# First stage of a graph layer: three buffers of pairs in place of two, three chunks loaded first, the weights of queries and keys loaded later

## The chip, the core and the metric

One core of a Trainium2 chip runs the whole layer as one program. TensorE (PE) multiplies, VectorE (DVE), ScalarE (ACT) and GpSimd (POOL) work element by element, and SyncE (SP) issues most DMAs. POOL issues the indirect ones. The metric is the device time of one execution in microseconds; lower is better.

## What is computed

```python
xn = _layernorm(x, axis=-1)                       # x: 6250 x 512
x = x + gnn(xn, edges, W1, b1, W2, b2) + mix(xn, w_qkv, w_proj, b_proj)
...
agg = jax.ops.segment_sum(x[src], dst, num_segments=N_NODES)   # 100000 edges, dst sorted
h = jax.nn.relu((x + agg) @ W1 + b1)
...
q = jax.nn.softmax(q, axis=-1)                    # q, k, v = xn @ w_qkv, 8 heads
k = jax.nn.softmax(jax.nn.elu(k) + 1.0, axis=-2)
...
x = x + ffn(_layernorm(x))                        # shared FFN and two routed expert banks
```

## The kernel before

The 6250 rows of x are 49 tiles of 128 rows by 512 columns and stay in SBUF (`agg`, in the tensor `arena`). The rest works in a second SBUF tensor, `work`, whose parts are reused from stage to stage.

The first stage normalises x and writes it to DRAM as pairs. A pair is the float16 value of a number (high) and the float16 of what is left (low); the gathers of the edge sum read such rows of `xn_pair` (1024 float16 a row). The 49 tiles go in nine chunks of 3, 4, 7, 7, 7, 7, 7, 5 and 2 tiles (`CHUNKS`, numbered 0 to 8). For each chunk:

- SP loads it (`x_load`, L448).
- DVE takes its statistics (`stats`: L1366 of each tile, then L1371). POOL turns them into a scale and a shift (`scale_of`: L693, L694, L696, L699).
- ACT normalises in place (`normed`, L831) and writes the high halves into a buffer (`high`, recorded under the helper's line L824).
- The low halves are written by DVE (`low`, L1376). In chunks 2 to 5 POOL writes the first four tiles (L705) and DVE the other three.
- SP stores the buffer (`pairs_store`, L474).

There are two buffers of seven tiles, used in turn, so `high(c)` waits until chunk c-2 has been stored (`pair_stored`). Each engine runs its own fixed program. SP issues, in this order: chunks 0 and 1 of x, the edge lists, `wq_sb` and `wk_sb` (1 MB each), the other seven chunks of x, two tables of edge windows (L468), the nine stores. All of these go into one hardware queue.

Between the chunks the edges are planned (`plan`, L1441 to L1487): DVE computes from the edge lists, PE turns the result, POOL fetches some windows again from the stored tables (L715, it waits for `tables_stored` after `scale_of(4)` and before `low(3)`), and ACT and DVE copy the result into `edge_src` and `edge_node`.

PE's main work begins once ACT, behind its last `high(8)`, has copied the first turned tile (`xn_t`). Tiles 0 to 2 get their queries and keys (L1023); from tile 3 on, matmuls on gathered rows (`segment`, L1102) lie between. POOL's gathers (L724) and SP's reloads of pairs (`pair_load`, L498) wait for all nine stores. `rows`, where the gathers land, lies over the two buffers; its last part is zeroed by DVE (L1500) before the gathers of the eighth window, since a gather skips a padded index and leaves there what was there.

Of the kernel before, what the change touches and what calls it, by code (L numbers as in the profile page):

```python
# [28 lines left out]
F16 = mybir.dt.float16  # L29
I32 = mybir.dt.int32  # L30
# [34 lines left out]
RING = 8  # L65
# [72 lines left out]
def gps_layer(nc, x, src, dst, w1, b1, w2, b2, w_qkv, w_proj, b_proj, wr_sp, br_sp, wr_fq, br_fq,  # L138
              ws1, bs1, ws2, bs2, w1_sp, b1_sp, w2_sp, b2_sp, w1_fq, b1_fq, w2_fq, b2_fq, out):
    with ExitStack() as ctx:  # L140
# [3 lines left out]
        def sem(name):  # L144
            return ctx.enter_context(nc.semaphore(name))
# [36 lines left out]
        wq_sb = part(arena, AGG, [KC, D])  # L182
        wk_sb = part(arena, AGG + KC * D, [KC, D])
# [26 lines left out]
        head = sb("head", [P, 3, HEADS], F32)  # L210


        pairs_out = part(work, 0, [2 * CHUNK * 2 * D], F16)
        stats6 = part(work, 7168, [CHUNK, 6])

        pw = 7232
        dst_w = part(arena, AGG + 2 * KC * D, [WSLOTS, WIN], I32)
        src_w = part(arena, AGG + 2 * KC * D + 1024, [WSLOTS, WIN], I32)
        local = part(arena, AGG + 2 * KC * D + 2048, [WSLOTS, WIN])
        off_tile = part(arena, AGG + 2 * KC * D + 3072, [WSLOTS, WIN])  # L220
        x_dst = part(work, pw + 0, [WIN], I32)
        x_src = part(work, pw + 256, [WIN], I32)
        x_local = part(work, pw + 512, [WIN])
        x_off = part(work, pw + 768, [WIN])
        reach = part(work, pw + 1024, [WSLOTS, TILES])
        below = part(work, pw + 1224, [WSLOTS, TILES])
        bounds = part(work, pw + 1424, [TILES])
        tile_no = part(work, pw + 1476, [WSLOTS])
        minus_first = part(work, pw + 1480, [WSLOTS])
        agg_off = part(work, pw + 1484, [WSLOTS])  # L230
        x_none = part(work, pw + 1488, [1])
        x_idx = part(work, pw + 1490, [1], I32)
        x_minus = part(work, pw + 1492, [1])
        x_win = part(work, pw + 1494, [1])
# [97 lines left out]
        plan_own = sem("plan_own")  # L332
        below_summed, at_summed = sem("below_summed"), sem("at_summed")
        win_in, edge_turned, edge_ready = sem("win_in"), sem("edge_turned"), sem("edge_ready")
        rows_set = sem("rows_set")
        tail_zeroed, x_landed = sem("tail_zeroed"), [sem(f"x_landed{c}") for c in range(LAST + 1)]
        bn_own, rs_own, shift_ready = sem("bn_own"), sem("rs_own"), sem("shift_ready")
        xn_done, hi_done, lo_done = sem("xn_done"), sem("hi_done"), sem("lo_done")
        pair_stored = [sem(f"pair_stored{k}") for k in range(2)]
        wq_landed, wk_landed, wv_landed, zeros_stored = (  # L340
            sem("wq_landed"), sem("wk_landed"), sem("wv_landed"), sem("zeros_stored"))
        pair_landed, xn_ready = [sem(f"pair_landed{k}") for k in range(PAIR_BUFS)], sem("xn_ready")
# [40 lines left out]
        pool_mark, act_mark, dve_mark, sp_mark = sem("pool_mark"), sem("act_mark"), sem("dve_mark"), sem("sp_mark")  # L383

        LOWS = [sum(2 if 2 <= c < LAST - 2 else 1 for c in range(k + 1)) for k in range(LAST + 1)]
        STORED = [16 * len(range(k, LAST + 1, 2)) for k in range(2)]

        def pair_of(c):

            n = CHUNKS[c][1] - CHUNKS[c][0]  # L390
            at = c % 2 * (CHUNK * 2 * D)
            return pairs_out[:, at:at + n * 2 * D].rearrange("p (t h d) -> p t h d", t=n, h=2)

        def rows_in(c):
# [25 lines left out]
        def weight_tiles(w):  # L420
            return w.rearrange("(c p) n -> p c n", p=P)
# [11 lines left out]
        def _(sp):  # L433
# [12 lines left out]
            def x_load(c):  # L446
                t0, t1 = CHUNKS[c][0], min(CHUNKS[c][1], TILES - 1)
                sp.dma_start(agg_tiles[:, t0:t1, :],  # L448
                             x[t0 * P:t1 * P, :].rearrange("(t p) d -> p t d", p=P)).then_inc(x_landed[c], 16)

            x_load(0)
            x_load(1)
            sp.wait_ge(pads_set, 2)
            for to, of in ((dst_w, dst), (src_w, src)):
                flat = to.rearrange("p a b -> p (a b)")
                sp.dma_start(flat[0:EVEN, :], of[0:EVEN * WROW].rearrange("(p e) -> p e", e=WROW)).then_inc(ends_in, 16)
                for p in range(EVEN, WPARTS):
                    n = min(WROW, EDGES - p * WROW)
                    sp.dma_start(flat[p:p + 1, 0:n], of[p * WROW:p * WROW + n].unsqueeze(0)).then_inc(ends_in, 16)
            sp.dma_start(wq_sb, weight_tiles(w_qkv)[:, :, 0:D]).then_inc(wq_landed, 16)  # L460
            sp.dma_start(wk_sb, weight_tiles(w_qkv)[:, :, D:2 * D]).then_inc(wk_landed, 16)
            for c in range(2, LAST + 1):
                x_load(c)
            sp.wait_ge(tail_zeroed, 1)
            sp.dma_start(agg_tiles[0:TAIL, TILES - 1, :], x[(TILES - 1) * P:N, :]).then_inc(x_landed[LAST], 16)
# [4 lines left out]
            def pairs_store(c):  # L470

                t0, t1 = CHUNKS[c]
                sp.wait_ge(lo_done, LOWS[c])
                sp.dma_start(xn_pair[rows_of(t0, t1 - t0), :].rearrange("(t p) d -> p t d", p=P),  # L474
                             pair_of(c).rearrange("p t h d -> p t (h d)")).then_inc(pair_stored[c % 2], 16)

            def q_store(n):
                sp.wait_ge(q_exp, n + 1)
# [5 lines left out]

            for c in range(LAST + 1):
                pairs_store(c)

            def col(v, c):
                return v.rearrange("(c p) -> p c", c=c)
# [9 lines left out]
                             ).then_inc(pair_landed[m % PAIR_BUFS], 16)  # L499

            sp.wait_ge(edge_ready, 8)
            for k in range(2):
                sp.wait_ge(pair_stored[k], STORED[k])
            for m in range(PAIR_BUFS):
                pair_load(m)
# [155 lines left out]
        def _(pool):  # L661
# [64 lines left out]
                                        bounds_check=last_node, oob_is_err=False).then_inc(landed, 16)  # L726

            pool.wait_ge(edge_ready, 8)
            for k in range(2):
                pool.wait_ge(pair_stored[k], STORED[k])  # L730
            def rows_gather(w):
                if w >= RING:
                    pool.wait_ge(seg_done, w - RING + 1)
                for h in range(2):
                    s = 2 * (w % RING) + h
                    gather(rows[:, s, :], edge_src[:, w, h:h + 1], row_in[s])

            for w in range(RING - 1):
                rows_gather(w)
            pool.wait_ge(rows_set, 1)  # L740
            for w in range(RING - 1, WROWS + RING):
                rows_gather(w)

            for t in range(TILES):
# [77 lines left out]
        def _(act):  # L822
# [10 lines left out]

            def high(c):
                act.wait_ge(xn_done, CHUNKS[c][1])
                if c >= 2:
                    act.wait_ge(pair_stored[c % 2], 16 * (c // 2))
                copy(pair_of(c)[:, :, 0, :], rows_in(c)).then_inc(hi_done, 1)

            def k_exponent(n):  # L840
# [510 lines left out]
        def _(dve):  # L1351
# [528 lines left out]
```

## Time and profile before

| | us |
|---|---|
| median of 3 runs | 2383.25 (2379.67 to 2387.22) |
| the profiled execution, its time | 2389.36 |
| the profiled execution, its span | 2387.6 |
| PE busy in it | 2206.0 (92%) |
| DVE, POOL, ACT busy in it | 1381.6, 1397.9, 590.6 |
| last store of pairs landed, after the span's start | 109.07 |

The time of the profiled execution is 6.1 us above the median and 1.8 us above its own span. In the first fortieth of the span (59.7 us) PE is hardly busy, in the second 2 tenths, and from then on nine tenths for most of the way, with a gap around 1700 us. The first stage is short against the whole; what it takes is nearly all time without PE.

### The profile page before, as it was taken

How to read it: one execution, taken by the hardware profiler on the slowest of the kernel's cores; microseconds unless marked ns; L12 is line 12 of the kernel's file. 1: busy time of each engine (PE TensorE's matmuls, PEld its weight loads, DVE VectorE, ACT ScalarE, POOL GpSimd, SP SyncE). 2: the span in 40 equal slices, each digit the busy share in tenths (PEclk: the TensorE clock that was granted, in tenths of full speed). 3: DMA queues.
4: the chain of work that ended last, by engine and by line, in shares of the span. 5: the costliest groups of instructions: out<-in, count | busy, mean ns of one | idle time of the engine just before them, and what ended most of it. 6: DMA issues, size and time to landing. Idle time of an engine off the chain costs nothing.

```text
span 2387.6 us, 37239 instructions
## 1 busy us (share of the span) xinstructions
PE 2206.0 (92%) x10448; PEld 1349.1 (57%) x10449; DVE 1381.6 (58%) x2613; ACT 590.6 (25%) x1414; POOL 1397.9 (59%) x1360
## 2 busy tenths in 40 slices
PE   0299999999999999999989999999499989999998
PEld 0044444444444444444467777777377766776776
DVE  6656666666777776666645555554644445554554
ACT  3722222222111111111222222222122223332332
POOL 2767777777777777777742222220278735554554
PEclk9999999999999999999999999999699999999999
DMA  8688888888888878888754444444377577665664
GB/s 307 229 288 268 266 264 269 253 263 251 259 273 270 283 249 287 267 257 267 228 160 137 124 144 136 130 133 157 95 251 269 212 238 242 217 188 166 198 193 140
DMA packets 235053, 526.90 MB, mean 221 GB/s; under 512 B 45398, under 2 KB 54102, under 8 KB 234672
## 3 DMA queue, kind: packets, MB, share of 16 engines
q0 software_dynamic: 96416, 282.22, 38.5%
q1 hardware_dynamic: 138512, 243.14, 30.1%
q8 instruction: 63, 1.03, 0.2%
q14 instruction: 62, 0.51, 0.1%
HBM read 409.20 MB, written 149.76 MB: 234 GB/s over the span
## 4 chain that ended last, share of the span: by engine, by line
PE 85%; DMA 4%; DVE 4%; POOL 3%; issue 3%; ACT 1%; DVEq 0%; SPq 0%; POOLq 0%; ACTq 0%
PE bank L1023 58%; PE bank L1102 15%; PE bank L1017 6%; PE bank L1144 6%; POOL work L724 2%; DMA edge_node<-base_rows,work 2%; DMA arena<-in_x_dram 1%; ACT work L824 1%; POOL work L705 0%; ACT arena L831 0%; DVE work L1366 0%; DMA arena<-in_L_ffn_b_fq_dram 0%; DMA work<-xn_pair,edge_src 0%; DMA work<-in_L_ffn_br_fq_dram 0%; DMA xn_pair<-work 0%
## 5 line engine op out<-in xcount | busy, mean ns | idle before, releaser
L724 POOL DMA_INDIRECT work<-xn_pair,edge_src x882 | 929.4, 1054 | 286.7 <-issue 244.1
L1023 PE MATMUL bank<-arena,work 128*128 128x512 f32 (+1 forms) x2016 | 924.3, 597 | 24.0 <-ACT work L824 24.0
L1023 PEld LDWEIGHTS bank<-arena,work 128*128 128x128 f32 x2016 | 367.8, 191 | 392.8 <-issue 338.3
L1023 PE MATMUL bank<-work 128*128 128x128 f32 (+1 forms) x3164 | 456.8, 296 | 18.1 <-DVE work L1820 9.3
L1023 PEld LDWEIGHTS bank<-work 128*128 128x128 f32 x3164 | 401.9, 195 | 123.3 <-issue 119.0
L1403 DVE TENSOR_TENSOR arena<-bank,arena 128x512 f32 x392 | 270.3, 690 | 309.0 <-PE bank L1102 295.8
L1102 PE MATMUL bank<-work 128*128 128x512 f16 x1764 | 437.7, 379 | 11.8 <-issue 10.1
L824 ACT ACTIVATE work<-bank 128x512 f32<-128x512 f32 x410 | 239.5, 597 | 534.4 <-PE bank L1017 524.1
L1102 PEld LDWEIGHTS bank<-work 128*128 128x128 f16 x1764 | 171.5, 100 | 254.6 <-issue 127.4
L1017 PE MATMUL bank<-ident,work 128*128 128x128 f32 x1436 | 217.8, 275 | 32.7 <-DVE work L1764 17.1
L1017 PEld LDWEIGHTS bank<-ident,work 128*128 128x128 f32 x1436 | 176.1, 143 | 89.0 <-issue 51.5
L751 POOL TENSOR_TENSOR work<-work,minus_half 128x1 f32<-128x1 f32 x49 | 27.3, 557 | 334.7 <-DVE work L1651 334.7
L1023 PE MATMUL bank<-work,arena 128*128 128x128 f32 x1600 | 186.9, 275 | 0.8 <-ACT work L824 0.8
L1023 PEld LDWEIGHTS bank<-work,arena 128*128 128x128 f32 x1600 | 182.8, 192 | 1.6 <-issue 1.5
L1391 DVE TENSOR_TENSOR work<-node,edge_node 128x256 f16<-128x256 f16 x441 | 182.8, 416 | 0.0
L1144 PE MATMUL bank<-work 128*128 128x512 f32 x392 | 176.3, 592 | 0.3 <-ACT work L878 0.3
L980 ACT ACTIVATE work<-bank,work 128x128 f32<-128x128 f32 x224 | 70.2, 364 | 296.1 <-PE bank L1023 293.1
L767 POOL DMA_INDIRECT slot_x<-work x98 | 100.0, 1020 | 70.1 <-DVE work L1764 49.1
L1144 PEld LDWEIGHTS bank<-work 128*128 128x128 f32 x392 | 74.4, 190 | 78.0 <-issue 70.3
L798 POOL DMA_INDIRECT half_rows<-work x56 | 59.7, 1066 | 93.8 <-DVE work L1813 82.4
L798 POOL DMA_INDIRECT out_dram<-work x56 | 58.8, 1050 | 87.8 <-DVE work L1813 84.1
L856 ACT ACTIVATE work<-work 128x512 f32<-128x512 f32 x49 | 30.9, 630 | 316.7 <-DVE work L1429 316.7
(170 smaller groups left out, 1559.6 us busy)
## 6 DMA issues: line engine op xcount, KB each, us to landing
slot_x<-work SPq DMA_DIRECT2D x56, 515.0 KB, 5.1
work<-slot_x SPq DMA_DIRECT2D x112, 257.5 KB
work<-xn_pair SPq DMA_DIRECT2D x95, 256.0 KB, 4.9
work<-xn_pair,edge_src POOLq DMA_INDIRECT x882, 4.6
q_rows<-work SPq DMA_DIRECT2D x49, 256.0 KB, 3.8
k_rows<-work SPq DMA_DIRECT2D x49, 256.0 KB, 3.6
work<-k_rows SPq DMA_DIRECT2D x49, 256.0 KB, 4.1
work<-q_rows SPq DMA_DIRECT2D x49, 256.0 KB, 4.4
```

The costliest lines, as they stand in the source:

```text
L724: pool.indirect_dma_start(out=to, out_offset=None, in_=xn_pair[:, :], in_offset=bass.IndirectOffsetOnAxis(ap=index, axis=0), bounds_check= ...
L767: pool.indirect_dma_start(out=slot_x[:, :], out_offset=bass.IndirectOffsetOnAxis(ap=slot_now[:, 2 * k + b:2 * k + b + 1], axis=0), in_=sta ...
L798: pool.indirect_dma_start(out=to[:, :], out_offset=bass.IndirectOffsetOnAxis(ap=token_now[k], axis=0), in_=ye[k % 2], in_offset=None, boun ...
L824: return act.activation(to, of, ACT.Copy, **kw)
L856: act.activation(q_out[n % 2], q_out[n % 2], ACT.Exp).then_inc(q_exp, 1)
L980: act.activation(he_t[k % 2][:, m, :], bank[2 + k % 2][:, m * P:(m + 1) * P], ACT.Gelu, bias=columns[:, bass.ds(at + m, 1)]).then_inc(e_ac ...
L1017: last = pe.transpose(to[:, c * P:(c + 1) * P], tile[:, c * P:(c + 1) * P], ident[:, :])
L1023: last = pe.matmul(to, s, m, start=c == 0, stop=c == len(stationary) - 1)
L1102: last = pe.matmul(to, pick[:, u, h, :], rows[:, 2 * u + h, half * D:(half + 1) * D], start=h + half == 0, stop=h + half == 2)
L1144: last = pe.matmul(bank[c][:, :], k_in[n % K_BUFS][:, c * P:(c + 1) * P], xn_tile[(REST + n) % 2], start=n == 0, stop=True, skip_group_che ...
L1391: dve.tensor_tensor(pick[:, w % RING], repeat(node16[:, :], 2), spread(edge_node[:, w, :], P), ALU.is_equal).then_inc(pick_ready, 1)
L1403: dve.tensor_tensor(to, bank[4 + w % SEG_BANKS][:, :], to, ALU.add).then_inc(seg_added, 1)
```

## The change

There are three buffers of seven tiles (21 tiles, `PAIR_OUT`). Chunks 0 and 1 (3 and 4 tiles) share buffer 0, chunk 2 gets buffer 1, chunk 3 buffer 2, then 4, 5, 6 go to buffers 0, 1, 2, and 7 and 8 (5 and 2 tiles) share buffer 0. `high` waits for a store from chunk 4 on only: chunk 4 for the stores of 0 and 1, 5 for 2, 6 for 3, 7 and 8 for 4. SP loads chunks 0, 1 and 2 ahead of the edge lists, and `wq_sb` and `wk_sb` behind the third store. The small tensors of the plan move to other places of `work`. Since the three buffers cover all of `rows` with finite numbers, the zeroing and POOL's wait for it go; DVE waits for all nine stores before its first work on queries in place of it.

```diff
+PAIR_OUT = 3
+OUT_BUF = (0, 0, 1, 2, 0, 1, 2, 0, 0)
+OUT_TILE = (0, 3, 0, 0, 0, 0, 0, 0, 5)
...
-        pairs_out = part(work, 0, [2 * CHUNK * 2 * D], F16)
+        pairs_out = part(work, 0, [PAIR_OUT * CHUNK * 2 * D], F16)
...
-            at = c % 2 * (CHUNK * 2 * D)
+            at = (OUT_BUF[c] * CHUNK + OUT_TILE[c]) * 2 * D
...
-            x_load(0)
-            x_load(1)
+            for c in range(3):
+                x_load(c)
...
-            sp.dma_start(wq_sb, weight_tiles(w_qkv)[:, :, 0:D]).then_inc(wq_landed, 16)
-            sp.dma_start(wk_sb, weight_tiles(w_qkv)[:, :, D:2 * D]).then_inc(wk_landed, 16)
-            for c in range(2, LAST + 1):
+            for c in range(3, LAST + 1):
                 x_load(c)
...
             for c in range(LAST + 1):
                 pairs_store(c)
+                if c == 2:
+                    sp.dma_start(wq_sb, weight_tiles(w_qkv)[:, :, 0:D]).then_inc(wq_landed, 16)
+                    sp.dma_start(wk_sb, weight_tiles(w_qkv)[:, :, D:2 * D]).then_inc(wk_landed, 16)
...
-            for w in range(RING - 1):
-                rows_gather(w)
-            pool.wait_ge(rows_set, 1)
-            for w in range(RING - 1, WROWS + RING):
+            for w in range(WROWS + RING):
                 rows_gather(w)
...
                 act.wait_ge(xn_done, CHUNKS[c][1])
-                if c >= 2:
-                    act.wait_ge(pair_stored[c % 2], 16 * (c // 2))
+                if c >= 4:
+                    act.wait_ge(pair_stored[OUT_BUF[c]], 16 * OUT_BUF[:4 if c == 4 else 7 if c > 6 else c].count(OUT_BUF[c]))
...
             dve.wait_ge(edge_ready, 8)
-            dve.memset(rows[:, 2 * RING - 2:, :].rearrange("p a b -> p (a b)"), 0.0).then_inc(rows_set, 1)
+            for k in range(PAIR_OUT):
+                dve.wait_ge(pair_stored[k], STORED[k])
```

SP's program from its second load on, before (`work` holds the buffers, `xn_pair` is the table of pairs in DRAM):

```order
L448 DMA arena<-in_x_dram 128x4x512
L456 DMA arena<-in_dst_dram 96x1024 [waits pads_set]
...
L460 DMA arena<-in_L_mix_w_qkv_dram 128x4x512
L461 DMA arena<-in_L_mix_w_qkv_dram 128x4x512
L448 DMA arena<-in_x_dram 128x7x512 x5
...
L468 DMA dst_win<-arena 98x1024 [waits ends_in]
L468 DMA src_win<-arena 98x1024
L474 DMA xn_pair<-work 128x3x1024 [waits lo_done]
L474 DMA xn_pair<-work 128x4x1024 [waits lo_done]
L474 DMA xn_pair<-work 128x7x1024 [waits lo_done] x5
```

and now:

```order
L449 DMA arena<-in_x_dram 128x4x512
L449 DMA arena<-in_x_dram 128x7x512
L457 DMA arena<-in_dst_dram 96x1024 [waits pads_set]
...
L449 DMA arena<-in_x_dram 128x7x512 x4
...
L467 DMA dst_win<-arena 98x1024 [waits ends_in]
L467 DMA src_win<-arena 98x1024
L473 DMA xn_pair<-work 128x3x1024 [waits lo_done]
L473 DMA xn_pair<-work 128x4x1024 [waits lo_done]
L473 DMA xn_pair<-work 128x7x1024 [waits lo_done]
L487 DMA arena<-in_L_mix_w_qkv_dram 128x4x512
L488 DMA arena<-in_L_mix_w_qkv_dram 128x4x512
L473 DMA xn_pair<-work 128x7x1024 [waits lo_done] x4
```

One load of seven tiles moved ahead of the edge lists, and the two weight loads moved from ahead of the other chunks to between the stores of chunks 2 and 3.

ACT's program from `normed(2)` to `high(4)`, before:

```order
L831 ACTIVATE arena<-arena,shift,rstd 128x512 [waits shift_ready]
L831 ACTIVATE arena<-arena,shift,rstd 128x512 x6
L824 ACTIVATE work<-arena 128x7x512 [waits pair_stored0,xn_done]
L831 ACTIVATE arena<-arena,shift,rstd 128x512 [waits shift_ready]
L831 ACTIVATE arena<-arena,shift,rstd 128x512 x6
L824 ACTIVATE work<-arena 128x7x512 [waits pair_stored1,xn_done]
...
L824 ACTIVATE work<-arena 128x7x512 [waits pair_stored0,xn_done]
```

and now:

```order
L830 ACTIVATE arena<-arena,shift,rstd 128x512 [waits shift_ready]
L830 ACTIVATE arena<-arena,shift,rstd 128x512 x6
L823 ACTIVATE work<-arena 128x7x512 [waits xn_done]
L830 ACTIVATE arena<-arena,shift,rstd 128x512 [waits shift_ready]
L830 ACTIVATE arena<-arena,shift,rstd 128x512 x6
L823 ACTIVATE work<-arena 128x7x512 [waits xn_done]
...
L823 ACTIVATE work<-arena 128x7x512 [waits pair_stored0,xn_done]
```

The instructions stand in the same order; the copies of chunks 2 and 3 no longer wait for a store.

DVE's program where the stage ends and the queries begin (`low(7)`, `low(8)`, then the first tile's queries), before:

```order
L1376 TENSOR_TENSOR work<-arena,work 128x5x512 [waits hi_done]
L1376 TENSOR_TENSOR work<-arena,work 128x2x512 [waits hi_done]
L1500 MEMSET work 128x1024 [waits edge_ready]
L1423 TENSOR_REDUCE head<-bank 128x8 [waits q_done,pads_set]
L1429 TENSOR_TENSOR work<-bank,head 128x512 [waits q_top]
L1386 TENSOR_TENSOR work<-work 128x512 [waits pair_landed0]
```

and now:

```order
L1375 TENSOR_TENSOR work<-arena,work 128x5x512 [waits hi_done]
L1375 TENSOR_TENSOR work<-arena,work 128x2x512 [waits hi_done]
L1422 TENSOR_REDUCE head<-bank 128x8 [waits pair_stored2,pads_set,pair_stored1,q_done,pair_stored0,edge_ready]
L1428 TENSOR_TENSOR work<-bank,head 128x512 [waits q_top]
L1385 TENSOR_TENSOR work<-work 128x512 [waits pair_landed0]
```

The zeroing went, and the first reduction of a query tile waits for all stores of pairs.

## Rows read from the trace of the kernel before

**Rows 1.** The page's fourth part: the chain that ended last, shares by engine

```profile
PE 85%; DMA 4%; DVE 4%; POOL 3%; issue 3%; ACT 1%; DVEq 0%; SPq 0%; POOLq 0%; ACTq 0%
```

**Rows 2.** Windows: length, busy time (instructions) of PE, PEld, DVE, ACT, POOL; granted clock, DMA share, GB/s

```profile
10.00:15.00 5.00, 0.00 (x0) 0.00 (x0) 1.76 (x7) 4.95 (x6) 1.73 (x4) 1.00 1.02 330
15.00:20.00 5.00, 0.00 (x0) 0.00 (x0) 0.00 (x0) 4.51 (x5) 0.00 (x0) 1.00 1.05 387
...
54.00:55.00 1.00, 0.00 (x0) 0.00 (x0) 0.00 (x0) 1.00 (x1) 0.00 (x0) 1.00 0.13 51
...
95.00:100.00 5.00, 0.00 (x0) 0.00 (x0) 2.30 (x2) 4.46 (x5) 3.44 (x4) 1.00 0.74 271
...
134.00:500.00 366.00, 366.00 (x1225) 172.41 (x1224) 238.10 (x442) 83.66 (x138) 274.51 (x271) 1.00 0.84 268
```

**Rows 3.** ACT in order of time: start, us, instruction, count, [idle before, what ended it]

```profile
31.74 5.05 ACT L831 ACTIVATE arena<-arena,shift,rstd 128x512 f32<-128x512 f32 x7 [12.20 <-POOL shift L699]
53.83 3.19 ACT L824 ACTIVATE work<-arena 128x3584 f16<-128x3584 f32 x1 [17.05 <-DMA xn_pair<-work]
...
76.84 5.04 ACT L831 ACTIVATE arena<-arena,shift,rstd 128x512 f32<-128x512 f32 x7 [2.17 <-POOL shift L699]
...
85.01 5.03 ACT L831 ACTIVATE arena<-arena,shift,rstd 128x512 f32<-128x512 f32 x7
...
97.51 2.34 ACT L824 ACTIVATE work<-arena 128x2560 f16<-128x2560 f32 x1 [0.54 <-DMA xn_pair<-work]
...
103.74 1.06 ACT L824 ACTIVATE work<-arena 128x1024 f16<-128x1024 f32 x1 [2.48 <-DMA xn_pair<-work]
104.71 0.58 ACT L824 ACTIVATE work<-bank 128x512 f32<-128x512 f32 x1
```

**Rows 4.** DVE in order of time, the same columns

```profile
8.91 2.47 DVE L1366 BATCH_NORM_STATS2 work<-arena 128x6 f32<-128x512 f32 x4 [1.16 <-DMA arena<-in_x_dram]
...
22.52 4.25 DVE L1366 BATCH_NORM_STATS2 work<-arena 128x6 f32<-128x512 f32 x7 [10.73 <-DMA arena<-in_x_dram]
...
113.28 2.77 DVE L1391 TENSOR_TENSOR work<-node,edge_node 128x256 f16<-128x256 f16 x8
116.45 0.69 DVE L1411 SCALAR_TENSOR_TENSOR work<-bank,work 128x512 f32<-128x512 f32 x1 [0.39 <-ACT work L846]
```

**Rows 5.** POOL in order of time, the same columns

```profile
38.69 2.21 POOL L693 TENSOR_SCALAR spread_of<-moments 128x7 f32<-128x7 f32 x1 [6.99 <-DVE moments L1371]
...
42.90 0.20 POOL L699 TENSOR_TENSOR shift<-shift,rstd 128x7 f32<-128x7 f32 x1
57.10 5.65 POOL L705 TENSOR_TENSOR work<-arena,work 128x2048 f16<-128x2048 f32 x1 [14.00 <-ACT work L824]
...
66.05 2.71 POOL L715 DMA_INDIRECT work<-src_win,work  x1 [0.74 <-issue]
...
70.14 4.07 POOL L705 TENSOR_TENSOR work<-arena,work 128x2048 f16<-128x2048 f32 x1
74.29 0.27 POOL L693 TENSOR_SCALAR spread_of<-moments 128x7 f32<-128x7 f32 x1
```

**Rows 6.** DMA issues of the first 130 us: size, median us from issue to landing

```profile
xn_pair<-work SPq DMA_DIRECT2D x1, 1024.0 KB, 14.2
...
xn_pair<-work SPq DMA_DIRECT2D x1, 768.0 KB, 12.3
work<-xn_pair SPq DMA_DIRECT2D x3, 256.0 KB, 4.1
```

**Rows 7.** SP's queue in order of time: start, us from first to last issue, what

```profile
41.46 64.98 SPq L474 DMA_DIRECT2D xn_pair<-work  x9
109.07 1.29 SPq L498 DMA_DIRECT2D work<-xn_pair  x3
```

**Rows 8.** The chain that ended last, from 12 to 110 us: start, us, what

```profile
97.21 6.45 DMA xn_pair<-work
```

**Rows 9.** PE in order of time, columns as in Rows 3

```profile
105.34 5.91 PE L1023 MATMUL bank<-arena,work 128*128 128x512 f32 x8 [20.37 <-ACT work L824]
...
120.93 3.60 PE L1023 MATMUL bank<-arena,work 128*128 128x512 f32 x8
```

More of the change, by code:

```diff
@@ L210, in gps_layer @@
         head = sb("head", [P, 3, HEADS], F32)
-        pairs_out = part(work, 0, [2 * CHUNK * 2 * D], F16)
-        stats6 = part(work, 7168, [CHUNK, 6])
-        pw = 7232
+        pairs_out = part(work, 0, [PAIR_OUT * CHUNK * 2 * D], F16)
+        stats6 = part(work, 11240, [CHUNK, 6])
         dst_w = part(arena, AGG + 2 * KC * D, [WSLOTS, WIN], I32)
@@ L220, in gps_layer @@
         off_tile = part(arena, AGG + 2 * KC * D + 3072, [WSLOTS, WIN])
[L221 to L234, printed above, removed]
+        x_dst = part(work, 15360, [WIN], I32)
+        x_src = part(work, 15616, [WIN], I32)
+        x_local = part(work, 15872, [WIN])
+        x_off = part(work, 16128, [WIN])
+        reach = part(work, 10752, [WSLOTS, TILES])
+        below = part(work, 10952, [WSLOTS, TILES])
+        bounds = part(work, 11152, [TILES])
+        tile_no = part(work, 11204, [WSLOTS])
+        minus_first = part(work, 11208, [WSLOTS])
+        agg_off = part(work, 11212, [WSLOTS])
+        x_none = part(work, 11216, [1])
+        x_idx = part(work, 11218, [1], I32)
+        x_minus = part(work, 11220, [1])
+        x_win = part(work, 11222, [1])
         rows = part(work, 0, [2 * RING, 2 * D], F16)
@@ L334, in gps_layer @@
         win_in, edge_turned, edge_ready = sem("win_in"), sem("edge_turned"), sem("edge_ready")
-        rows_set = sem("rows_set")
         tail_zeroed, x_landed = sem("tail_zeroed"), [sem(f"x_landed{c}") for c in range(LAST + 1)]
@@ L338, in gps_layer @@
         xn_done, hi_done, lo_done = sem("xn_done"), sem("hi_done"), sem("lo_done")
-        pair_stored = [sem(f"pair_stored{k}") for k in range(2)]
+        pair_stored = [sem(f"pair_stored{k}") for k in range(PAIR_OUT)]
         wq_landed, wk_landed, wv_landed, zeros_stored = (
@@ L385, in gps_layer @@
         LOWS = [sum(2 if 2 <= c < LAST - 2 else 1 for c in range(k + 1)) for k in range(LAST + 1)]
-        STORED = [16 * len(range(k, LAST + 1, 2)) for k in range(2)]
+        STORED = [16 * OUT_BUF.count(k) for k in range(PAIR_OUT)]
         def pair_of(c):
             n = CHUNKS[c][1] - CHUNKS[c][0]
-            at = c % 2 * (CHUNK * 2 * D)
+            at = (OUT_BUF[c] * CHUNK + OUT_TILE[c]) * 2 * D
             return pairs_out[:, at:at + n * 2 * D].rearrange("p (t h d) -> p t h d", t=n, h=2)
@@ L474, in pairs_store @@
                 sp.dma_start(xn_pair[rows_of(t0, t1 - t0), :].rearrange("(t p) d -> p t d", p=P),
-                             pair_of(c).rearrange("p t h d -> p t (h d)")).then_inc(pair_stored[c % 2], 16)
+                             pair_of(c).rearrange("p t h d -> p t (h d)")).then_inc(pair_stored[OUT_BUF[c]], 16)
             def q_store(n):
@@ L501, in _ @@
             sp.wait_ge(edge_ready, 8)
-            for k in range(2):
+            for k in range(PAIR_OUT):
                 sp.wait_ge(pair_stored[k], STORED[k])
@@ L728, in _ @@
             pool.wait_ge(edge_ready, 8)
-            for k in range(2):
+            for k in range(PAIR_OUT):
                 pool.wait_ge(pair_stored[k], STORED[k])
@@ L1499, in _ @@
             dve.wait_ge(edge_ready, 8)
-            dve.memset(rows[:, 2 * RING - 2:, :].rearrange("p a b -> p (a b)"), 0.0).then_inc(rows_set, 1)
+            for k in range(PAIR_OUT):
+                dve.wait_ge(pair_stored[k], STORED[k])
             dve.wait_ge(pads_set, 5)
```

## The prediction

> **What bounds the kernel now.** I read the page's chain first: PE holds 85% of it [rows 1]. Then the windows: from 134 to 500 us PE is busy 366.00 of 366 us, but it does nothing of weight before 105.34 us [rows 2, 9]. So what is saved ahead of PE's first query matmul moves all that follows, as long as the engines that feed PE keep their lead. That matmul waited 20.37 us for ACT, whose copy of the first turned tile ended at 104.71 + 0.58 = 105.29 [rows 3, 9]. So ACT's order in time comes next. Its two long waits are 12.20 us for the shift of chunk 2, because DVE got that chunk only at 22.52 [rows 3, 4], and 17.05 us at high(2) for the store of chunk 0, which was issued at 41.46 behind all loads and took 12.3 us to land [rows 3, 6, 7]. Behind high(2) ACT is nearly dense: 51.46 us from 53.83 to 105.29, with waits of 2.17, 0.54 and 2.48, so 46.3 us of work [rows 3].
>
> **Chunk 2 earlier.** Chunk 1 landed at 8.91 and chunk 2 at 22.52, 13.6 us later [rows 4]. A chunk of 7 tiles is 1.835 MB, 4.7 us at the 387 GB/s of the loads [rows 2]. The remaining 8.9 us went to the edge lists (0.8 MB) and the weights (2.1 MB), at the 330 GB/s of 10 to 15 us [rows 2]: 2.5 and 6.4 us. Now chunk 2 follows chunk 1: it lands at 13.7, 8.8 us sooner. DVE and POOL were idle ahead of its statistics, so normed(2) goes from 31.74 to 22.9, and ends at 28.0 instead of 36.8 [rows 3]. The edge lists land at 16.2, while the plan, behind stats(2) and low(0), wants them at 20.2, 8.8 us before its old place; they are covered by 4 us.
>
> **The wait of high(2) goes.** It starts at 28.0 in place of 53.83: 25.8 us. What is late next has to be followed through ACT's 46.3 us.
>
> - normed(3) needs the shift of chunk 3, which was ready at 42.90 + 0.20 = 43.1 [rows 5]. DVE and POOL had no store to wait for up to there, and chunk 3 lands at 20.9, before DVE is ready for it at about 25. So that is 43.1 - 8.8 = 34.3. ACT ends high(2) at 31.1: a new wait of 3.2 us. Before, this was hidden under the wait for the store.
> - high(3) waits for nothing and, with the copies of `edge_src`, ends at 43.8; normed(4) at 48.9. The shift of chunk 4 comes from POOL: low(2) from 34.3 for 4.07 us, then the four steps of scale_of, 2.5 us (74.29 to 76.8 for a chunk of seven) [rows 3, 5], so 40.9: covered. The 5.65 us of low(2) before are 4.07 plus the time that DVE's low held POOL up [rows 5]; DVE now reaches its low(2) at about 41, after POOL.
> - high(4) needs the stores of chunks 0 and 1. These landed at 41.5 + 12.3 = 53.8 and about 55.7 [rows 6, 7]. All bytes ahead of them in the queue are the same but for the weights, so they land 6.4 us sooner, the second at 49.3: 0.4 us of waiting. Had the weights cost 5.4 us (2.1 MB at 387 GB/s), it would be 1.4.
> - POOL, free at 40.9, waits for the window tables, which no row dates. They lie just ahead of store 0 in the same queue. Its 0.79 MB are 2.0 us, so they landed at about 51.8, now 45.4. That is nearest to a row (53.83). The ends: not before POOL is ready, 40.9; not after store 0, 47.4. Then the two indirect fetches, 4.1 us (66.05 to 70.14), low(3) 4.07 and scale_of 2.5 [rows 5]: the shift of chunk 5 at 56.1. ACT has ended high(4) at 52.4: a new wait of 3.6 us, between 0 and 5.6.
> - high(5) needs store 2: its copy ends at about 43, it follows store 1 in the queue and lands at 51 to 54. ACT wants it at 61. Covered.
> - From normed(5) on the pace before was 8.17 us a chunk (76.84 to 85.01), with POOL just keeping up [rows 3]. I keep it.
> - high(6) needs store 3, now behind the weights. Its lows end at 53.7. The queue is through with store 2 at 50.8, with the weights at 57.2, with store 3 at 62.2. Two of the 16 DMA engines ran about 3.3 us late before (51 GB/s at a share of 0.13 from 52 to 55.5) [rows 2], so 65.5 at worst. ACT wants it at 69.3: 3.8 us of cover. Store 4 (at most 70.5) is wanted at 76.1.
> - The waits of 0.54 and 2.48 us at high(7) and high(8) go, since chunks 7 and 8 now wait for store 4.
>
> The sum for ACT: 25.8 + (2.17 + 0.54 + 2.48) - (3.2 + 0.4 + 3.6) = 23.8 us, so PE starts at about 81.5 instead of 105.34. The weights are there at 57 to 61; they have 20 us of cover.
>
> A rule of the Trainium skill speaks here: page "DMA: Bandwidth & Descriptors", section "Queues, rings and completion order", says that an engine's semaphore increment lands only after all earlier writes of that DMA engine. By it the store of chunk 3 can't be reported before both weight loads are through on the slowest engine, the later of my two times; without it the earlier one holds. The 12.3 us of store 0 agree with it. The sum is 23.8 either way, but a queue that is slower than I take it to be costs ACT at once under the rule, which raises the chance of the second case below.
>
> **The end of the stage.** The lead of the stores shrinks. Store 6 took 6.45 us from the end of its low [rows 8]. Now high(6) ends at 72.3, low(6) at 76.3, store 6 lands at 82.8. The last 1.84 MB (chunks 7 and 8) are ready at 82.5 and took 5.3 us behind store 6 before (103.7 to 109.07) [rows 3, 7]: 88.1. That is 21.0 us sooner, not 23.8. Three parties wait for it:
>
> - DVE's new wait. PE's first queries end 6 us after its start (5.91 for 8 records) [rows 9], at 87.5. DVE reduces at 88.2, 0.7 us late.
> - Behind it on DVE stand unpair(0), which needs a reload of 4.1 us [rows 6] issued at 88.1 and so at 92.3, eight matches of 2.77 us, and the finish of the first keys (116.45 + 0.69) [rows 4]. With everything 23.8 us sooner the last would end at 93.3; it now ends at 96.6. PE's second keys, which need it, stood at about 121.1 [rows 9], now 97.3. Covered, by 0.7 us.
> - The gathers start at 88.9 and PE's first segment at 133.77 - 23.8 = 110. Covered by far. The zeroing of 0.91 us was no one's wait.
>
> After that nothing is different. **The sum**: 2387.6 - 23.8 = 2363.8 of span, 2365.6 of the profiled time. The profiled execution lies 6.1 us above the median of three, so I take the saving off the median: 2383.25 - 23.8 = 2359.5.
>
> **Rivals.**
>
> 1. *The forecast*: 2359.5, from 2356 (tables at 40.9, 3.6 us more) to 2361.5 (tables at 47.4). 0.62.
> 2. *The queue takes over*: the stores go on at the 271 GB/s of 95 to 100 us [rows 2] instead of 366. The last four stores (5.5 MB) then take 20.3 instead of 15 us, the stage ends 5.3 us later, of which 0.7 is covered, and through the reload and DVE's order it holds up PE's second keys: 23.8 - 4.6 = 19.2, 2364. For it: the new stage moves the same 29 MB in 20 us less. Against it: the 271 is a mean over idle moments, and loads ran at 387. With ACT held at high(6) as well it may be 2368. 0.22.
> 3. *Only the buffers count*: chunk 2 lands no sooner, because three loads in a row fill the queue ahead of the edge lists and the plan holds the rest. Then 8.8 us are lost: gain 15.0, 2368. Against it: before, 4.6 MB were issued by 6.2 us without a hold-up, and the first three chunks and the lists are 4.4 MB. 0.06.
> 4. *More*: POOL and the port are less in the way than before since DVE's lows meet POOL's less often; 2.2 us of L693 at chunk 3 [rows 5] would be 0.3. Gain 26 to 28, 2356. 0.06.
> 5. *Slower*: PE's rate. Its first 8 records took 5.91 us where 8 later ones take 3.60 [rows 9], with the granted clock at 1.00 in every window shown [rows 2]. A record that runs at half the rate costs 0.45 us more. If PE, after its new idle stretch, stayed at the half rate for long, then from 23.8 / 0.45 = 53 such records on, a little over three tiles of queries and keys, the change loses. With 80 it would be 2383.25 - 23.8 + 36 = 2395.5. Against it: the idle stretch ahead gets no longer, and after 20 us of idling the loss was 2.3 us, some five records' worth. 0.04.
>
> **The numbers.** 0.3% is 7.1 us, about what a measurement of this kernel can tell from no change. Cases 1 to 4 all lie beyond it (0.96). From that I take 0.03 for a mixture of 2 and 3 that ends near 2377 and leave 0.93 for faster, 0.03 same, 0.04 slower. The median before scatters by 4 us to each side; with the ends 2356 and 2368 of the cases and 3 us of scatter below, one above, the range is 2353 to 2369.
>
> **What would show it.** Right: stats(2) at 13.7; high(2) at 28 with no wait; normed(3) after 3 us of waiting for POOL's shift; normed(5) after 3 to 4 us of the same; no wait of ACT for a store beyond 0.5 us; ACT's last copy ending at 81 to 82; the last store at 88; PE's second keys not waiting for DVE. Wrong: a wait of high(5) to high(8) for a store (case 2), stats(2) still beyond 20 (case 3), PE idle after its start for longer than before, or clearly more than 5.9 us for its first 8 records (case 5).

## The result and the profile after

| | before | after |
|---|---|---|
| median, us | 2384.08 (2379.67 to 2387.22, 4 runs) | 2360.54 (2357.76 to 2362.78, 4 runs) |
| ratio, 95% interval | | 0.9905 (0.9886 to 0.9924) |
| span of the profiled execution, us | 2387.6 | 2361.1 |
| PE busy in it, us | 2206.0 | 2206.1 |
| ACT's last copy of the stage ends, us | 105.29 | 82.19 |
| last store of pairs landed, us | 109.07 | 88.52 |
| PE's first segment starts, us | 133.77 | 110.81 |

The change saves 23.5 us by the medians. PE does the same 2206 us of work and starts it 23 us sooner. The page's chain gives PE 88% of the span, where it was 85% [rows 1]:

```profile
PE 88%; DMA 3%; DVE 3%; issue 2%; POOL 2%; ACT 1%; SPq 0%; DVEq 0%; POOLq 0%; ACTq 0%
```

ACT in order of time, the rows that answer to [rows 3]:

```profile
22.93 5.05 ACT L830 ACTIVATE arena<-arena,shift,rstd 128x512 f32<-128x512 f32 x7 [3.34 <-POOL shift L701]
28.02 3.19 ACT L823 ACTIVATE work<-arena 128x3584 f16<-128x3584 f32 x1
34.53 5.04 ACT L830 ACTIVATE arena<-arena,shift,rstd 128x512 f32<-128x512 f32 x7 [3.33 <-POOL shift L701]
...
50.90 3.19 ACT L823 ACTIVATE work<-arena 128x3584 f16<-128x3584 f32 x1 [1.84 <-DMA xn_pair<-work]
56.70 5.04 ACT L830 ACTIVATE arena<-arena,shift,rstd 128x512 f32<-128x512 f32 x7 [2.62 <-POOL shift L701]
...
64.88 5.03 ACT L830 ACTIVATE arena<-arena,shift,rstd 128x512 f32<-128x512 f32 x7
...
81.61 0.58 ACT L823 ACTIVATE work<-bank 128x512 f32<-128x512 f32 x1
```

Read it from the top. normed(2) starts 8.8 us sooner, and high(2) at 28.02 has no bracket: the 17.05 us of waiting are gone. Three smaller waits have come up behind it: 3.33 us for POOL's shift of chunk 3, 1.84 us for a store and 2.62 us for the shift of chunk 5. They had been covered before: ACT was late anyway. From 56.70 to 64.88 the pace is 8.18 us a chunk, and no later copy waits.

DVE, then POOL, in order of time; these answer to [rows 4] and [rows 5]:

```profile
13.90 4.25 DVE L1365 BATCH_NORM_STATS2 work<-arena 128x6 f32<-128x512 f32 x7 [2.33 <-DMA arena<-in_x_dram]
...
88.54 0.69 DVE L1422 TENSOR_REDUCE head<-bank 128x8 f32<-128x512 f32 x1 [5.34 <-DMA xn_pair<-work]
...
91.22 0.69 DVE L1385 TENSOR_TENSOR work<-work 128x512 f32<-128x512 f16 x1 [1.26 <-DMA work<-xn_pair]
...
94.50 0.69 DVE L1410 SCALAR_TENSOR_TENSOR work<-bank,work 128x512 f32<-128x512 f32 x1
```

```profile
46.75 1.26 POOL L717 DMA_INDIRECT work<-src_win,work  x1 [4.04 <-DMA src_win<-arena]
48.32 1.65 POOL L717 DMA_INDIRECT work<-dst_win,work  x1 [0.30 <-issue]
50.00 4.08 POOL L707 TENSOR_TENSOR work<-arena,work 128x2048 f16<-128x2048 f32 x1
```

Chunk 2 lands at 13.90 instead of 22.52. POOL stands idle for 4.04 us until the tables of windows have landed; this is the source of the 2.62 us on ACT (fetch_late below takes them away). DVE's first reduction now waits for the last store.

PE in order of time, for [rows 9]:

```profile
82.24 6.05 PE L1022 MATMUL bank<-arena,work 128*128 128x512 f32 x8 [17.41 <-ACT work L823]
88.14 0.60 PE L1016 MATMUL bank<-ident,arena 128*128 128x128 f32 x4
88.57 3.60 PE L1022 MATMUL bank<-arena,work 128*128 128x512 f32 x8
94.00 3.70 PE L1022 MATMUL bank<-arena,work 128*128 128x512 f32 x8 [1.83 <-ACT work L823]
97.54 0.60 PE L1016 MATMUL bank<-ident,arena 128*128 128x128 f32 x4
97.98 3.60 PE L1022 MATMUL bank<-arena,work 128*128 128x512 f32 x8
```

PE's order behind its start is that of before, moved by 23.1 us. DVE's new wait ended at 88.54 and PE's first queries at 82.24 + 6.05 = 88.29, so the wait cost 0.25 us on DVE and nothing on PE.

**Beyond the stage.** The spans differ by 26.5 us, 3.5 more than the first segment. Of these, 3.2 us are in one group of PE's instructions, the idle time before the segment matmuls. The groups by line, before and after:

```profile
L1102 PE MATMUL bank<-work 128*128 128x512 f16 x1764 | 437.7, 379 | 11.8 <-issue 10.1 <-DVE arena L1403 1.0 <-DMA work<-xn_pair,edge_src 0.7
```

```profile
L1101 PE MATMUL bank<-work 128*128 128x512 f16 x1764 | 438.2, 380 | 8.2 <-issue 6.9 <-DVE arena L1402 1.0
```

The part called issue was 10.1 before and 6.9 after. Over the ten runs below it took values from 3.5 to 9.4 with unchanged work in that stage, and 3.5 for the changed kernel itself in its second profile. The 10.1 of before lies just above these values and comes from a single profile. I take it for scatter, which is likely and not shown; the medians agree with it (23.5 against 23.0 at the first segment).

On the zeroing that went: up to 1650 us of the run before, the 882 gathers of 128 rows moved 205.0 MB, which is what the 100000 edges take at 2 KB each (204.8) and not 112896 rows (231.2). So the padded indices moved nothing, and what the gathers leave untouched is what the buffers held.

### The profile page after: what moved, and what is told of

The parts are those of the page before. It is cut to its first block, busy times and chain, and to the rows that moved or that the text cites. A ratio compares the mean times of both kernels' runs of the same rounds, so it can differ in the third digit from the quotient of the medians.

```text
span 2361.1 us, 37240 instructions
## 1 busy us (share of the span) xinstructions
PE 2206.1 (93%) x10448; PEld 1350.9 (57%) x10449; DVE 1382.7 (59%) x2612; ACT 590.1 (25%) x1414; POOL 1386.1 (59%) x1360
## 4 chain that ended last, share of the span: by engine, by line
PE 88%; DMA 3%; DVE 3%; issue 2%; POOL 2%; ACT 1%; SPq 0%; DVEq 0%; POOLq 0%; ACTq 0%
PE bank L1022 60%; PE bank L1101 15%; PE bank L1143 7%; PE bank L1016 6%; DMA edge_node<-base_rows,work 1%; DMA work<-q_rows 1%; ACT arena L830 1%; ACT work L823 1%; DMA arena<-in_x_dram 1%; POOL work L726 0%; POOL work L707 0%; DVE work L1365 0%; DMA arena<-in_L_ffn_b_fq_dram 0%; DMA work<-xn_pair,edge_src 0%; POOL rstd L698 0%
## 5 line engine op out<-in xcount | busy, mean ns | idle before, releaser
L797 POOL DMA_INDIRECT half_rows<-work x56 | 58.4, 1044 | 96.6 <-DVE work L1813 89.0
L797 POOL DMA_INDIRECT out_dram<-work x56 | 58.2, 1040 | 88.5 <-DVE work L1813 84.8
```

Source lines behind the costliest of these rows:

```text
L797: pool.indirect_dma_start(out=to[:, :], out_offset=bass.IndirectOffsetOnAxis(ap=token_now[k], axis=0), in_=ye[k % 2], in_offset=None, boun ...
```

## The experiments

The theory: the stage is a chain of ACT, POOL and DVE in which the weights' 2.1 MB delayed first chunk 2, then the tables and the first stores; the third buffer takes the store out of the chain; the queue itself has room. The main rivals: the queue is the limit; the order of loads is worth nothing; PE's rate at its start. Each kernel was compared with the kernel before on the same chip.

| kernel | ACT's last copy ends | first segment | median, us | ratio, 95% interval |
|---|---|---|---|---|
| changed | 82.19 | 110.81 | 2360.54 | 0.9905 (0.9886 to 0.9924) |
| buffers_only | 88.47 | 117.56 | 2368.57 | 0.9932 (0.9911 to 0.9954) |
| order_only | 99.93 | 127.73 | 2375.96 | 0.9978 (0.9966 to 0.9989) |
| weights_before_tables | 87.03 | 115.05 | 2365.16 | 0.9929 (0.9905 to 0.9953) |
| weights_twice | 82.86 | 111.95 | 2360.79 | 0.9912 (0.9889 to 0.9935) |
| fetch_late | 79.96 | 108.02 | 2361.67 | 0.9918 (0.9892 to 0.9945) |
| warm_pe | 82.42 | 110.95 | 2360.69 | 0.9912 (0.9879 to 0.9946) |
| warm_wait_late | 82.02 | 108.29 | 2359.21 | 0.9908 (0.9875 to 0.9942) |
| fetch_late_warm | 79.83 | 107.79 | 2357.28 | 0.9898 (0.9866 to 0.9930) |
| fetch_late_warm17 | 80.06 | 106.33 | 2357.58 | 0.9892 (0.9873 to 0.9911) |
| changed_again | 82.02 | 111.28 | 2359.55 | 0.9901 (0.9882 to 0.9921) |

A median of this kernel is good to some 2 or 3 us. ACT's moments in the trace repeat to some tenths (82.19 and 82.02 in the two profiles of the changed kernel), PE's first segment to about half a us (110.81 and 111.28). So small steps are judged by the moments, with one profile of each kernel.

### The parts alone

buffers_only keeps the three buffers and takes back the order:

```diff
-            for c in range(3):
+            for c in range(2):
                 x_load(c)
...
+            sp.dma_start(wq_sb, ...); sp.dma_start(wk_sb, ...)
-            for c in range(3, LAST + 1):
+            for c in range(2, LAST + 1):
                 x_load(c)
...
-                if c == 2:
-                    sp.dma_start(wq_sb, ...); sp.dma_start(wk_sb, ...)
```

> Three buffers, but SP's order of before: chunks 0 and 1, edge lists, both weights, then chunks 2 to 8. Theory (the chain of ACT and POOL, with the tables of windows as its second gate): chunk 2 again at 22.5 us, high(2) at 36.8 without a wait, tables 6.4 us later than in the changed kernel (46.7 there), so the shift of chunk 5 at 63 and PE's first queries at 88.6 against 82.24. Gain 16.7 us, about 2367. Rival A (the order of the loads is worth nothing, since stores and not loads were waited for): gain 23, 2360.5. Rival B (all of the 8.8 us of chunk 2 are lost): PE's first queries at 91, 2369.

ACT's last copy ended at 88.47, and PE started at 88.52, where the theory had it; the time was 2368.57. ACT, POOL and DVE in order of time:

```profile
36.68 3.19 ACT L822 ACTIVATE work<-arena 128x3584 f16<-128x3584 f32 x1
...
62.98 5.04 ACT L829 ACTIVATE arena<-arena,shift,rstd 128x512 f32<-128x512 f32 x7 [2.04 <-POOL shift L700]
```

```profile
52.27 1.26 POOL L716 DMA_INDIRECT work<-src_win,work  x1 [0.90 <-DMA src_win<-arena]
...
54.91 4.07 POOL L706 TENSOR_TENSOR work<-arena,work 128x2048 f16<-128x2048 f32 x1
59.06 1.66 POOL L694 TENSOR_SCALAR spread_of<-moments 128x7 f32<-128x7 f32 x1
```

```profile
55.99 4.61 DVE L1374 TENSOR_TENSOR work<-arena,work 128x1536 f16<-128x1536 f32 x1
```

high(2) runs at 36.68 without a wait, as said. The fetches start at 52.27 against 46.75, so the weights delay the tables by 5.5 us. The 6.3 us at ACT's end are these 5.5, less 0.6 since the second fetch took 1.04 instead of 1.65, plus 1.4 since L694 took 1.66 (0.27 in the changed kernel) while a low of DVE was ending, from 55.99 to 60.60. The theory had 6.4 us from the tables alone; that the sum came out at 6.3 is luck. Rival A (no loss) falls. Rival B lies near in time, but its way does not hold, as the third experiment shows.

order_only puts the new order on the two buffers of before:

```diff
-            x_load(0)
-            x_load(1)
+            for c in range(3):
+                x_load(c)
...
-            sp.dma_start(wq_sb, ...); sp.dma_start(wk_sb, ...)
...
                 pairs_store(c)
+                if c == 2:
+                    sp.dma_start(wq_sb, ...); sp.dma_start(wk_sb, ...)
```

> Two buffers as before, but the new order of loads and the weights behind the third store. Theory: high(2) still waits for the store of chunk 0, which now lands at 44.5 us instead of 53.8; behind it the pace of before. PE's first queries at 96, gain 9.3 us, about 2375. Rival (the order alone frees the queue, so buffers hardly matter): high(2) waits for less than 5 us, gain of 15 or more, 2368 or less.

The gain was 5.4 us at ACT's end, not 9.3. ACT in order of time:

```profile
22.93 5.05 ACT L832 ACTIVATE arena<-arena,shift,rstd 128x512 f32<-128x512 f32 x7 [3.36 <-POOL shift L700]
48.50 3.19 ACT L825 ACTIVATE work<-arena 128x3584 f16<-128x3584 f32 x1 [20.52 <-DMA xn_pair<-work]
```

The store of chunk 0 landed at 48.4, 5.4 us sooner than the 53.8 of before. ACT was at the wait 8.8 us earlier and only waited longer. My 44.5 came from the changed kernel's issue list, where that store shows 8.4 us from issue to landing. There the stores of chunks 0 and 1 share one semaphore, so a count of 16 can be reached by increments of both, and I take it that the row is no landing time. Here each has its own and the same store shows 12.2, as it showed 12.3 before. The issue rows of the two kernels, changed first:

```profile
xn_pair<-work SPq DMA_DIRECT2D x1, 768.0 KB, 8.4
```

```profile
xn_pair<-work SPq DMA_DIRECT2D x1, 768.0 KB, 12.2
```

The kernel itself waits for the sum of both, 32, and is not touched by this. From the buffers alone ACT's end moves 16.8 us, from the order alone 5.4, from both 23.1. So they add up to within 1 us.

### What the weights' place costs

weights_before_tables leaves chunk 2 early and puts the weights behind the last load of a whole chunk:

```diff
             for c in range(3, LAST + 1):
                 x_load(c)
+            sp.dma_start(wq_sb, ...); sp.dma_start(wk_sb, ...)
...
-                if c == 2:
-                    sp.dma_start(wq_sb, ...); sp.dma_start(wk_sb, ...)
```

> The changed kernel with the two weight loads behind the last load of a whole chunk, ahead of the tables of windows and of the stores. Chunk 2 stays early. Theory: what the weights cost is the date of the tables, so this is as late as three buffers with the old order: tables at 53, shift of chunk 5 at 63, PE's first queries at 88.6, gain 16.7 us, 2367. Rival (the early chunk 2 is what the new order brings): PE's first queries at 83, 2361.

ACT in order of time:

```profile
27.98 3.19 ACT L822 ACTIVATE work<-arena 128x3584 f16<-128x3584 f32 x1
...
56.39 3.19 ACT L822 ACTIVATE work<-arena 128x3584 f16<-128x3584 f32 x1 [7.36 <-DMA xn_pair<-work]
61.55 5.04 ACT L829 ACTIVATE arena<-arena,shift,rstd 128x512 f32<-128x512 f32 x7 [1.97 <-POOL shift L700]
```

high(2) runs at 27.98, as early as in the changed kernel, and yet ACT's last copy ends at 87.03, 4.8 us later than there and only 1.4 sooner than in buffers_only (36.68 and 88.47). Those 8.7 us at the front are lost again at high(4), which waits 7.36 us for the stores, and at POOL's fetch, which starts at 52.22. The 1.4 us are DVE's low, which was done earlier here (POOL's next step took 0.27 instead of 1.66). So the early chunk 2 by itself brings next to nothing; what the weights pushed back was the tables and the first stores.

weights_twice asks how much room the queue has:

```diff
                 if c == 2:
                     sp.dma_start(wq_sb, ...); sp.dma_start(wk_sb, ...)
+                    sp.dma_start(half_rows[0:D, :]..., weight_tiles(w_qkv)[:, :, 0:D]).then_inc(extra_copied, 16)
+                    sp.dma_start(half_rows[D:2 * D, :]..., weight_tiles(w_qkv)[:, :, D:2 * D]).then_inc(extra_copied, 16)
```

> The changed kernel with another 2.1 MB in the queue right behind the weights (the same bytes copied within DRAM to rows that are overwritten later). Theory: the store of chunk 3 has some 7 us of cover, so it lands at 68 to 69 us and high(6), at 69.9, waits for less than 1 us; the last store lands at 88.5 to 90. Within 1.5 us of the changed kernel, 2360 to 2362. Rival (the queue is the limit of the new stage): all that follows moves by the 5.4 to 6.4 us of the extra bytes, 2366.

```profile
70.61 3.19 ACT L827 ACTIVATE work<-arena 128x3584 f16<-128x3584 f32 x1 [0.88 <-DMA xn_pair<-work]
...
82.28 0.58 ACT L827 ACTIVATE work<-bank 128x512 f32<-128x512 f32 x1
```

The issue rows of the store of chunk 3, changed kernel first:

```profile
xn_pair<-work SPq DMA_DIRECT2D x1, 1792.0 KB, 11.4
```

```profile
xn_pair<-work SPq DMA_DIRECT2D x1, 1792.0 KB, 15.3
```

It was issued at 54.11 and 55.22, so it landed at 65.5 in the changed kernel, 4.4 us before high(6), and 5.0 us later here. ACT's row shows high(6) waiting 0.88 us for it. ACT's last copy ended 0.67 us later, the last store at 89.2 instead of 88.5. Another 2.1 MB at this place costs 0.7 us at ACT, not 5 or 6. The first segment came 1.1 us later, 0.5 of it because PE's first 8 records took 6.52 us instead of 6.05. The queue is not the limit of the new stage, but the cover of that store is used up by twice the bytes of the weights.

### The waits that came up

fetch_late takes POOL's wait for the tables out of ACT's way:

```diff
+            low(3)
+            scale_of(5)
             pool.wait_ge(tables_stored, 32)
...
-            for c in range(5, LAST):
+            for c in range(6, LAST):
                 low(c - 2)
                 scale_of(c)
```

> The changed kernel, with POOL doing low(3) and scale_of(5) ahead of the two indirect fetches instead of behind them. Theory (POOL's wait for the tables is what keeps ACT idle 2.62 us before normed(5)): low(3) starts at 43 instead of 50.00, the wait of normed(5) goes, ACT's last copy ends at 79.6 instead of 82.19, all later moments 2.6 us sooner, 2358. Rival (the fetch is needed soon, and the extra windows then come late): DVE waits for them, normed(7) is late by what was saved, 2360.5 or more.

```profile
54.11 5.03 ACT L832 ACTIVATE arena<-arena,shift,rstd 128x512 f32<-128x512 f32 x7
...
62.63 5.04 ACT L832 ACTIVATE arena<-arena,shift,rstd 128x512 f32<-128x512 f32 x7 [0.27 <-POOL shift L701]
```

normed(5) starts at 54.11 with no wait, and PE's first segment came at 108.02, 2.8 us sooner. DVE then waited 3.8 us for the extra windows, which cost ACT only 0.27 us. By the moments the theory holds. The median, 2361.67, shows nothing of it; 2.8 us are inside its scatter.

The next three ask about PE's start. warm_pe fills PE's idle time with 16 matmuls whose result is overwritten:

```diff
+                if n == 0:
+                    for _ in range(16):
+                        pe.matmul(bank[1][:, :], ident[:, :], agg_tile(0), start=True, stop=True)
                 queries(n)
```

> The changed kernel with 16 extra matmuls (identity by a tile of x, into the bank of the first queries, overwritten by them) ahead of PE's first queries, in its idle time from 65 to 82 us. Theory of the slow start (PE's first 8 records take 6.05 us because it has idled): they take 3.6 us, the queries are done at 85.9. But DVE may only reduce them once all pairs are stored, at 88.5, so of the 2.4 us won less than 1.5 reaches PE's first segment (110.81 before). Rival (the slow records have another cause, as the granted level, which stood at 0.50 there): they stay at 6 us and nothing moves.

```profile
82.47 3.70 PE L1022 MATMUL bank<-arena,work 128*128 128x512 f32 x8 [1.74 <-ACT work L823]
...
92.47 5.36 PE L1022 MATMUL bank<-arena,work 128*128 128x512 f32 x8 [2.43 <-ACT work L823]
```

A record is one entry of the trace; the 16 extra matmuls left 32 of them, two each. The first 8 of the queries took 3.70 us, so it was the idling ahead of them that made the start slow. The granted clock alone can't have been it: it stood at 1.00 here, but also in changed_again, where the first 8 records took 6.69 us behind 17.41 us of idling:

```profile
80.00:85.00 5.00, 2.92 (x4) 1.37 (x5) 3.03 (x2) 1.99 (x3) 0.00 (x0) 1.00 0.99 364
```

But the first segment did not move (110.95). DVE could reduce only at 88.70, when the last store had landed, so PE idled 2.43 us before its second queries, and those were slow instead: 5.36 us.

warm_wait_late also moves DVE's wait for the stores behind the first tile's reduction and subtraction:

```diff
-            for k in range(PAIR_OUT):
-                dve.wait_ge(pair_stored[k], STORED[k])
...
                 keys_queries(n)
                 if n == 0:
+                    for k in range(PAIR_OUT):
+                        dve.wait_ge(pair_stored[k], STORED[k])
                     unpair(0)
```

> The same extra matmuls, and DVE's wait for the stores of pairs moved behind the first tile's reduction and subtraction, ahead of its first reload. Theory (DVE's new wait is covered by PE's slow start and by nothing else): DVE reduces at 86 instead of 88.5 and PE's first segment comes 2.0 to 2.4 us sooner than 110.81. Rival (what follows waits for the reload of pairs anyway): no more than with the wait in its place.

The first segment came at 108.29, 2.5 us sooner than in the changed kernel. DVE reduced at 85.91. So the new wait is free only as long as PE starts slowly.

fetch_late_warm joins the three, with 13 extra matmuls:

> All three: fetches behind scale_of(5), 13 extra matmuls, DVE's wait behind the subtraction. Theory: 2.6 + 2.2 us sooner than the changed kernel, first segment at 106, 2356. Rival (the last stores, at 86 then, and the reload set the time): first segment at 108 or later.

The first segment came at 107.79: the late fetch worked, the warm start did not. ACT's copy ended at 79.83 and the extra matmuls at 76.3:

```profile
62.20 14.06 PE L1084 MATMUL bank<-arena,ident 128*128 128x512 f32 x26
79.88 5.40 PE L1024 MATMUL bank<-arena,work 128*128 128x512 f32 x8 [3.62 <-ACT work L825]
```

Behind 3.62 us of idling the records were slow again. fetch_late_warm17 has 17 extra matmuls:

> As fetch_late_warm, with 17 extra matmuls instead of 13, so that PE idles for about 1 us instead of 3.62 us ahead of its first queries. Theory (the idle stretch right ahead decides: 8 records took 3.70 us behind 1.63 to 1.83 us of idling, 5.36 to 5.40 behind 2.43 and 3.62): they take 3.7 us, first segment at 106.0, 2355. Rival (any idling at this place costs the start): 5.4 us again, first segment at 107.8.

```profile
62.43 17.55 PE L1084 MATMUL bank<-arena,ident 128*128 128x512 f32 x34
80.11 3.70 PE L1024 MATMUL bank<-arena,work 128*128 128x512 f32 x8
...
89.52 3.70 PE L1024 MATMUL bank<-arena,work 128*128 128x512 f32 x8 [1.83 <-ACT work L825]
```

The extra matmuls ended at 79.98, 0.13 us ahead of the queries. The records were fast, and the first segment came at 106.33. Beside it ran the changed kernel once more:

> The changed kernel once more, beside the one before it on the same chip, to compare them. Theory: first segment at 110.8, 2360.5 with a scatter of 2.5 us to each side; 4.8 us above the kernel beside it. Rival (a difference of this size in the first stage is lost in the scatter of the rest): less than 2 us above it.

Its first segment stood at 111.28, 4.95 us later, but its median only 1.97 us higher (2359.55 against 2357.58, ranges 2354.05 to 2365.71 and 2353.67 to 2361.08). In the two profiles, the spans are 2357.4 and 2356.7, and the group of segment matmuls gave back much of it: its issue part was 3.5 us in the changed kernel and 9.4 in the other. So the rival (lost in the scatter) can't be turned down by the medians. That these edits save 5 us of the first stage is shown by the moments; that the whole is faster by it is not shown.

## Why the prediction was right, point by point

The mechanism was right: the long wait went, smaller ones came up under it where it said, and PE's work moved by what ACT gained. Some sizes were off, and one of its signs missed: it wanted no wait of ACT for a store beyond 0.5 us, and high(4) waited 1.84. The median came out at 2360.54 where 2359.5 was said. That is closer than a median of this kernel is good for, and several small errors cancelled on the way, so the last microsecond is luck.

- **Chunk 2 earlier.** Said 13.7, was 13.90; normed(2) 22.9 and 22.93.
- **The split of the 8.9 us** between lists and weights (2.5 and 6.4) **was mis-sized.** Where the weights stand ahead of stores and tables they cost 5.4 to 5.5 us: store 0 at 48.4 against 53.8, the fetches at 52.27 against 46.75. That is the other bound I gave, 2.1 MB at 387 GB/s. So the lists took some 3.5 us of the 8.9. The slow stretch at the start goes with them: in the changed kernel the window from 15 to 20 us moved 336 GB/s with no weights in it.

```profile
15.00:20.00 5.00, 0.00 (x0) 0.00 (x0) 4.96 (x14) 4.56 (x5) 1.14 (x1) 1.00 1.03 336
20.00:25.00 5.00, 2.19 (x16) 1.59 (x16) 4.79 (x13) 2.07 (x3) 2.66 (x4) 1.00 1.05 387
```

- **high(4)**: from this follow most of its wait of 1.84 us (0.4 said, 1.4 for the bound) and of the delay of the tables, fetched at 46.75 (45.4 said).
- **The new wait of normed(3)**: 3.2 said, 3.33 measured.
- **The new wait of normed(5)**: 3.6 said, 2.62 measured; the tables were 1.3 us later, but ACT's high(4) ended 1.7 us later too, and the two fetches took 3.25 instead of 4.1 us. In the profile before, a low of DVE ran beside the first fetch (2.71 us); now it ran beside the second, which took 1.65 us, and the first took 1.26.
- **The sum for ACT**: 23.8 said, 23.1 measured. The three waits were 7.8 us together where I had 7.2.
- **The queue in order.** The page "DMA: Bandwidth & Descriptors" of the Trainium skill ("Queues, rings and completion order") has the increment land behind all earlier writes of that DMA engine. The store of chunk 3 landed at 65.5, the later of the two times I gave (62.2 and 65.5), and in weights_twice 5.0 us later, behind the extra bytes. That agrees with the rule, and as much with a queue that works in order and ends late on its slowest engines; no run tells the two apart. The cover was 4.4 us, near the 3.8 I had for the slowest engines; the 7 us that I took for weights_twice were not there.
- **The end of the stage**: last store said 88.1, was 88.52; DVE's reduction 88.2 and 88.54. The reload took 2.7 us instead of 4.1, so DVE's finish of the first keys came at 95.19 and not 96.6. PE's second keys stood at 98.14 (97.3 said) and had 3.0 us of cover, more than the 0.7 I gave.
- **The rivals.** The queue as the limit fell (weights_twice). The stores did go on at the low rate that it feared, 250 to 270 GB/s from 65 to 80 us, but the DMA engines were busy for 0.73 of it at most, since SP waited for the lows of the next store; from 80 to 85 us the same queue moved 363:

```profile
75.00:80.00 5.00, 0.00 (x0) 0.00 (x0) 2.81 (x2) 4.97 (x6) 3.29 (x4) 0.50 0.73 270
80.00:85.00 5.00, 2.76 (x4) 1.20 (x5) 3.20 (x2) 2.16 (x3) 0.00 (x0) 0.50 0.98 363
```

  "Only the buffers count" fell as a description of the change, since chunk 2 was early, but buffers_only shows its price: 6.3 us at ACT's end where 8.8 were said. "More" fell: POOL's step at chunk 3 stayed as slow as before, 2.21 us at 30.10. The slow rate of PE did not last: 6.05 us for the first 8 records, 5.91 before.

## What to carry to other kernels

When one long wait goes, follow the engine that had it through all its later steps: here 7.8 us of new waits came up under a wait of 17.05 us, and two of the three could be dated from rows of before; the third hung on a transfer that no row dated, and was an estimate with a range of 0 to 5.6 us. In a shared queue ask what stands behind a transfer that nobody needs soon; the bytes cost their time to what is waited for behind them (5.5 us ahead of the tables, 0.7 us where a store had cover), and the early arrival of one chunk is worth nothing if a later gate (here the tables) stays where it was. A wait that costs nothing may be covered by another fault, here PE's slow start.

## What was not expected of the hardware

- **Idling just before a matmul goes with its rate.** 8 records took 3.70 us behind 0.13 us and behind 1.63 to 1.83 us of idling, 5.36 behind 2.43, 5.40 behind 3.62, and 5.23 to 6.69 behind 17.4 to 20.4. The loss is 1.5 to 3.0 us, whether PE had idled for 2.4 or for 20 us.
- **The granted clock in the profile does not tell the slow start.** In the profile after it stood at 0.50, the lower of its two levels, from 35 us on, through PE's first matmuls, and at 1.00 again from 88 us; in that of before it stood at 1.00 all the time. The first 8 records took 6.05 and 5.91 us. In warm_pe it stood at 1.00 up to 92 us, fell to 0.50 within the 8 slow records of the second queries, and was back before they ended; in fetch_late_warm it did the same in the first. Of the ten slow starts, seven show 1.00 throughout. So it stays open whether all slow records are records at the lower level. The windows of warm_pe:

```profile
94.00:95.00 1.00, 1.00 (x2) 0.34 (x1) 1.00 (x4) 0.00 (x0) 0.69 (x2) 0.50 0.91 299
...
96.00:97.00 1.00, 1.00 (x4) 0.52 (x3) 0.00 (x0) 0.00 (x0) 0.85 (x1) 1.00 0.87 303
```

- **A low of DVE can hold up even a short step of POOL.** The low that ended at 60.60 in buffers_only went with 1.66 us for POOL's L694, which took 0.27 without it, and that alone moved ACT by 1.4 us. The low itself took 4.61 us where it takes 1.73 alone, as POOL's own low ran beside it.
